# Attention by groups of four heads, V stationary in four column groups, most probability tiles multiplied in fp32

### Which function is being tuned?

```python
x = x + 0.5 * _L0_ffn_ref(_layernorm(x, axis=-1), ...)
x = x + _L0_attn_ref(_layernorm(x, axis=-1), ...)
x = x + 0.5 * _L0_ffn_ref(_layernorm(x, axis=-1), ...)
x = x + 0.5 * _L1_ffn_ref(_layernorm(x, axis=-1), ...)
x = x + _L1_attn_ref(_layernorm(x, axis=-1), ...)
x = x + 0.5 * _L1_ffn_ref(_layernorm(x, axis=-1), ...)

# _L0_attn_ref, for each sequence and head
scores = jnp.einsum('bhnd,bhmd->bhnm', q, k) / jnp.sqrt(jnp.float32(d))
weights = jax.nn.softmax(scores, axis=-1)
inter = jnp.einsum('bhnm,bhmd->bhnd', weights, v)
return inter @ Wo + bo

# _L1_attn_ref, the same with a causal mask
scores = jnp.einsum('bqhd,bkhd->bhqk', Q, K) / math.sqrt(D_K)
scores = jnp.where(causal, scores, -jnp.inf)
attn = jax.nn.softmax(scores, axis=-1)
```

### Which lines change?

Attention goes by groups of four heads, 16 groups per layer; a step is one tile of 128 keys against 512 queries, for all four heads. `scores` and `head_max` make the same tiles as before (row-maximum tiles of fewer than 512 keys are now packed, several heads to a bank and one reduce, in the causal layer). ScalarE takes the exponential once, as fp32, except in the steps with key tile 0 of each half of the queries, where the pair is split into two fp16 parts as before: the high part by ScalarE or GpSimd, the low part by GpSimd.

`values` swaps the operands: V is stationary, the probabilities move, 512 columns at a time. Each of the four heads has its own group of 32 columns of the array (`tile_position`) and its own 32 partitions of one PSUM bank. A split tile is multiplied with 25 columns of V parts, twice; every other tile with 9 columns of V in fp32, once. The output has head and value on the partitions; ScalarE copies a half's sums to SBUF (`keep_sums`) and TensorE turns them and adds the three parts by a product with a 0/1 matrix (`pick_sums`). Row maxima, their split and the division go by half group: 32 per layer, with four heads in each.

Row maxima run one group (four heads) ahead, values three steps behind. Loads are five per group from a new layout of the parts in DRAM. The loops are unrolled. Buffers were moved to make room.

```diff
-LAG = 2
-W_RING = 4
-RING = 4
-EXP_ROUND = 16
+QUAD = 4
+QUADS = HEADS // QUAD
+QPB = H // QUAD
+HQ = NKT // 2
+UW = QUAD * HQ
+LAG = 3
+QK_RING = 3
+WS_RING = 8
+WP_RING = 4
+SELW = QUAD * VF
...
+            self.steps = [(hf, kt) for hf in range(2) for kt in range(HQ * (hf + 1) if self.causal else NKT)]
+            self.NS = len(self.steps)
+            self.first = [self.steps.index((hf, 0)) for hf in range(2)]
+            self.last = [self.first[1] - 1, self.NS - 1]
+
+            self.split = [(s, p) for s, (hf, kt) in enumerate(self.steps) for p in range(2) if kt == 0]
+            self.NF = len(self.split)
+            self.by_act = [(s, p) for s, p in self.split if (s + p) % 2 == 0]
+
+            self.rows = [self.row_tiles(hf) for hf in range(2)]
+            self.M = [len(r) for r in self.rows]
+
+            self.turn_at = ((self.first[1] + LAG - 1) if self.causal else self.first[1] + 1, 1)
+    def row_tiles(self, hf):
+
+        out = []
+        for qt in range(HQ * hf, HQ * (hf + 1)):
+            keys = (qt + 1) * P if self.causal else N
+            for c in range(0, keys, BLK):
+                w = min(BLK, keys - c)
+                n = min(QUAD, BLK // w)
+                for h in range(0, QUAD, n):
+                    out.append((qt, c, w, h, n))
+        return out
...
+            def load(g):
+
+                b, r, own = g // QPB, g % QK_RING, slice(g % QPB * QUAD, (g % QPB + 1) * QUAD)
+                for hf in range(2):
+                    q_src = qp[b, :, hf, own, :].rearrange("p h t -> p (h t)")
+                    sp.dma_start(qs[0:KQ, r, hf, :, :].rearrange("p h t -> p (h t)"),
+                                 bcast(q_src, 0, PARTS)).then_inc(s.qk_in[r], 16)
                 for a in range(PARTS):
-                    sp.dma_start(ks[a * 24:(a + 1) * 24, r, :], bcast(k_src[a], 0, PARTS)).then_inc(s.qk_in[r], 16)
-                sp.dma_start(vr[:, r, :, :], v_src).then_inc(s.qk_in[r], 16)
...
+            def exps(g, step):
+                lo = s.lo(step)
+                for p in range(2):
+                    t = s.tile(g, step, p)
+
+                    act.wait_ge(s.st_done, t + 1)
+                    if t >= WS_RING:
+
+                        act.wait_ge(s.pv_done, (t - WS_RING) // 2 + 1)
+                    st = ps[:, 2 * p:2 * p + 2, lo:BLK]
+                    last = nc.scalar.activation(ws[t % WS_RING][:, :, lo:BLK], st, ACT.Exp, scale=s.scale)
+                    if (step, p) in s.by_act:
+                        f = s.split_no(g, step, p)
+                        if f >= WP_RING:
+
+                            act.wait_ge(s.pv_done, split_step(s, f - WP_RING) + 1)
+                        last = nc.scalar.activation(wp[:, 0, f % WP_RING, :, lo:BLK], st, ACT.Exp, scale=s.scale)
                     last.then_inc(s.exp_done, 1)
 
-            act.sem_inc(s.exp_done, 2)
-
-            with act.Fori(0, HEADS // EXP_ROUND) as i:
-                for r in range(EXP_ROUND):
-                    exps(i, r)
+            def keep_sums(g, hf):
+
+                u = 2 * g + hf
+                act.wait_ge(s.pv_done, g * s.NS + s.last[hf] + 1)
+                if u >= 2:
+                    act.wait_ge(s.sel_done, u - 1)
+                nc.scalar.copy(raw[:, hf, :], ps[:, 6 + hf, :]).then_inc(s.ev_done, 1)
+
...
+            def head_max(g, hf, m):
+
+                qt, c, w, h0, n = s.rows[hf][m]
+                r = g % QK_RING
+                k = g * (s.M[0] + s.M[1]) + hf * s.M[0] + m
+                if m == 0 and hf == 0:
+
+                    pe.wait_ge(s.qk_in[r], 16 * LOADS * (g // QK_RING + 1))
+                if k >= 2:
+
+                    pe.wait_ge(s.red_done, k - 1)
+                diag = s.causal and c + w == (qt + 1) * P
+                for a in range(n):
+                    mm = nc.tensor.matmul(ps[:, 4 + k % 2, a * w:(a + 1) * w],
+                                          qs[0:KQ, r, hf, h0 + a, qt % HQ * P:(qt % HQ + 1) * P],
+                                          ks[0:KQ, r, h0 + a, c:c + w], start=True, stop=not diag,
                                           skip_group_check=True)
                     if diag:
-                        mm = nc.tensor.matmul(ps[:, 2 * (g % 2) + m, lo:lo + P], ident_bf, maskT, start=False,
+                        mm = nc.tensor.matmul(ps[:, 4 + k % 2, (a + 1) * w - P:(a + 1) * w], ident_bf, maskS,
+                                              start=False, stop=True, skip_group_check=True)
+                mm.then_inc(s.sm_done, 1)
...
+            def scores(g, step, p):
+                t, (hf, kt), r = s.tile(g, step, p), s.steps[step], g % QK_RING
+                if kt == 0 and p == 0:
+
+                    pe.wait_ge(s.m_in[hf], 16 * PARTS * (g + 1))
+                if t >= 2:
+
+                    pe.wait_ge(s.exp_done, t - 1)
+                lo, diag = s.lo(step), s.diagonal(step)
+                for a in range(2):
+                    h = 2 * p + a
+                    mm = nc.tensor.matmul(ps[:, h, lo:BLK], ks[0:KM, r, h, kt * P:(kt + 1) * P],
+                                          qs[0:KM, r, hf, h, lo:BLK], start=True, stop=not diag,
+                                          skip_group_check=True)
+                    if diag:
+                        mm = nc.tensor.matmul(ps[:, h, lo:lo + P], ident_bf, maskT, start=False,
                                               stop=True, skip_group_check=True)
                 mm.then_inc(s.st_done, 1)
 
...
+            def values(g, step):
+
+                (hf, kt), lo = s.steps[step], s.lo(step)
+                if kt == 0:
+
+                    if g:
+                        pe.wait_ge(s.nrm_done, 2 * g - 1 + hf)
+
+                    if hf == 0:
+                        pe.wait_ge(s.mf_ready, 2 * g + 2)
+                    elif g + 1 < QUADS:
+                        pe.wait_ge(s.mf_ready, 2 * g + 3)
+
+                def out(h):
+                    return ps[h * 32:h * 32 + VW, 6 + hf, lo:BLK], ps[h * 32:h * 32 + VF, 6 + hf, lo:BLK]
+
+                def half_value(h, a):
+                    f = s.split_no(g, step, h // 2)
+                    return nc.tensor.matmul(out(h)[0], vall[:, g * QUAD + h, kt, :], wp[:, a, f % WP_RING, h % 2, lo:BLK],
+                                            start=kt == 0 and a == 0, stop=False, skip_group_check=True,
+                                            tile_position=(0, h * 32))
+
+                def full_value(h):
+                    t = s.tile(g, step, h // 2)
+                    return nc.tensor.matmul(out(h)[1], vfull[:, g * QUAD + h, kt, :], ws[t % WS_RING][:, h % 2, lo:BLK],
+                                            start=False, stop=step == s.last[hf], skip_group_check=True,
+                                            tile_position=(0, h * 32))
+
+                pe.wait_ge(s.exp_done, s.tile(g, step, 1) + 1)
+                if kt == 0:
+                    pe.wait_ge(s.lo_pool, s.split_no(g, step, 1) + 1)
+                    for a in range(2):
+                        for h in range(QUAD):
+                            mm = half_value(h, a)
+                else:
+                    for h in range(QUAD):
+                        mm = full_value(h)
                 mm.then_inc(s.pv_done, 1)
 
+            def pick_sums(g, hf):
+
+                pe.wait_ge(s.ev_done, 2 * g + hf + 1)
+                for qt in range(HQ):
+                    mm = nc.tensor.matmul(ps[:, 6 + hf, qt * SELW:(qt + 1) * SELW], raw[:, hf, qt * P:(qt + 1) * P],
+                                          pick, start=True, stop=True, skip_group_check=True)
+                mm.then_inc(s.sel_done, 1)
+
+            for hf in range(2):
+                for m in range(s.M[hf]):
+                    head_max(0, hf, m)
+                if hf == 0:
+                    turn_max(0, 0)
+            for g in range(QUADS):
+                for step in range(s.NS):
+                    for p in range(2):
+                        scores(g, step, p)
+                        if g + 1 < QUADS:
+                            for hf, m in s.rows_at(step, p):
+                                head_max(g + 1, hf, m)
+                    if step >= LAG:
+                        values(g, step - LAG)
+                    elif g:
+                        values(g - 1, s.NS + step - LAG)
+                    if step == s.turn_at[1]:
+                        turn_max(g, 1)
+                    if step == s.turn_at[0] and g + 1 < QUADS:
+                        turn_max(g + 1, 0)
+                    if g and step == s.last[1] - s.NS + LAG + 2:
+                        pick_sums(g - 1, 1)
+                    if step == s.last[0] + LAG + 2:
+                        pick_sums(g, 0)
+            for step in range(s.NS - LAG, s.NS):
+                values(QUADS - 1, step)
+            pick_sums(QUADS - 1, 1)
             L = int(s.kind[4])
             def project(j):
...
+            def low_part(g, step, p):
+
```

(155 more changed lines are left out.)

265 lines of the change are left out of this document (87 added, 178 removed).

### Where does the old version spend its time?

One profiled execution on the slowest core, in us unless ns is written; L12 is line 12 of the kernel. 1 busy time (PEld: TensorE's weight loads), 2 busy tenths in 40 slices (PEclk: granted clock), 3 DMA queues, 4 the chain that ended last, 5 costly groups with the idle time before them and its releaser, 6 DMA issues.

```text
span 3673.4 us, 68218 instructions
## 1 busy us (share of the span) xinstructions
PE 2399.5 (65%) x22153; PEld 1532.8 (42%) x22440; DVE 2480.5 (68%) x4251; ACT 1953.7 (53%) x3051; POOL 1854.5 (50%) x1732
## 2 busy tenths in 40 slices
PE   2674458878777777874783277556666666665484
PEld 2564123333333333334673266134344343444374
DVE  5304889999988888876304720668888888896602
ACT  1232228888888888882232122326666666665121
POOL 0574007777777777770573067014444444443174
PEclk9997758888988898885897588557777777776597
DMA  3354110000000000001354122210000000000123
GB/s 85 117 163 125 39 46 21 19 19 19 22 20 20 19 23 20 19 12 49 114 161 118 35 60 75 79 46 24 27 24 24 26 23 26 24 23 8 42 81 108
DMA packets 148344, 184.34 MB, mean 50 GB/s; under 512 B 40416, under 2 KB 106880, under 8 KB 148096
## 3 DMA queue, kind: packets, MB, share of 16 engines
q1 hardware_dynamic: 129792, 145.22, 13.2%
q0 software_dynamic: 18432, 37.79, 3.9%
HBM read 133.64 MB, written 41.94 MB: 48 GB/s over the span
## 4 chain that ended last, share of the span: by engine, by line
POOL 38%; issue 32%; DVE 14%; PE 9%; DMA 3%; ACT 1%; SPq 1%; POOLq 1%; DVEq 0%; ACTq 0%
POOL work L354 20%; POOL results L875 6%; POOL work L866 6%; POOL mp L906 3%; PE ps L654 2%; PE ps L666 2%; POOL mp L904 2%; DMA work<-tokens_in,token_of 1%; POOL mrest L905 1%; PE ps L611 1%; PE ps L599 1%; DVE xnT L1091 1%; DVE x L1146 1%; DVE var L961 1%; DVE mean L955 1%
## 5 line engine op out<-in xcount | busy, mean ns | idle before, releaser
L354 POOL TENSOR_TENSOR work<-work 128x1024 f16<-128x1024 f32 (+2 forms) x640 | 955.8, 1506 | 485.0 <-ACT work L574 483.7
L1258 DVE TENSOR_REDUCE rowmax<-ps 128x1 f32<-128x512 f32 (+3 forms) x1792 | 1055.3, 625 | 194.7 <-PE ps L742 155.5
L572 ACT ACTIVATE work<-ps 128x1024 f32<-128x1024 f32 (+4 forms) x1152 | 889.5, 772 | 451.1 <-PE ps L773 298.3
L574 ACT ACTIVATE work<-ps 128x1024 f16<-128x1024 f32 (+4 forms) x1152 | 893.0, 776 | 0.0
L742 PE MATMUL ps<-ks,qs 96*128 96x512 bf16 (+3 forms) x1792 | 690.6, 436 | 112.2 <-DVE rowmax L1258 71.0
L794 PE MATMUL ps<-vr,work 128*128 128x25 bf16 x12800 | 481.2, 178 | 412.4 <-POOL work L354 350.9
L794 PEld LDWEIGHTS ps<-vr,work 128*128 128x128 f16 x12800 | 423.4, 100 | 760.1 <-issue 276.9
L866 POOL DMA_INDIRECT work<-tokens_in,token_of x288 | 292.9, 1017 | 560.1 <-DVE row_of L1108 473.6
L769 PE MATMUL ps<-qs,ks 128*128 128x512 bf16 (+3 forms) x1505 | 549.5, 427 | 39.9 <-ACT work L574 11.6
L354 DVE TENSOR_TENSOR work<-work 128x1024 f16<-128x1024 f32 (+2 forms) x512 | 472.6, 944 | 43.8 <-ACT work L574 41.9
L904 POOL TENSOR_TENSOR mp<-mf,nil 8x128 bf16<-8x128 f32 x128 | 56.9, 445 | 618.7 <-DVE mf L1273 618.7
(11 more groups left out here) (185 smaller groups left out, 2519.9 us busy)
## 6 DMA issues: line engine op xcount, KB each, us to landing
wts<-in_experts SPq DMA_DIRECT2D x80, 578.0 KB, 3.9
qs<-q_parts SPq DMA_DIRECT2D x128, 144.0 KB
ks<-k_parts SPq DMA_DIRECT2D x384, 48.0 KB
work<-results SPq DMA_DIRECT2D x64, 256.0 KB, 5.2
tokens_in<-xn SPq DMA_DIRECT2D x4, 2048.0 KB, 9.0
wts<-in_experts SPq DMA_DIRECT2D x16, 512.0 KB
vr<-vall SPq DMA_DIRECT2D x128, 50.0 KB
q_parts<-parts SPq DMA_DIRECT2D x48, 128.0 KB, 2.4
```

Source lines behind the costliest of these rows:

```text
L354: last = engine.tensor_tensor(span_of(wp[:, 1, slot, :], m, lo, w), span_of(ws[:, slot, :], m, lo, w), span_of(wp[:, 0, slot, :], m, lo, w ...
L572: nc.scalar.activation(span_of(ws[:, slot, :], m, lo, w), st, ACT.Exp, scale=s.scale)
L574: last = nc.scalar.activation(span_of(wp[:, 0, slot, :], m, lo, w), st, ACT.Exp, scale=s.scale)
L1258: v.tensor_reduce(rowmax[:, r, c // BLK, q:q + 1], ps[:, 4 + m % 2, 0:w], AX.X, ALU.max).then_inc(s.red_done, 1)
```

### How long did it take before?

| Stretch of the trace | length, us | PE busy | DVE busy | ACT busy | POOL busy | granted PE clock |
|---|---|---|---|---|---|---|
| whole span | 3673.4 | 65% | 68% | 53% | 50% | |
| 800 to 1600, inside attention without mask | 800 | 633.13 us | 718.23 us | 693.29 us | 605.39 us | 0.88 |
| 2400 to 3300, mostly causal attention | 900 | 586.04 us | 766.17 us | 559.55 us | 401.05 us | 0.75 |

### What was predicted before the run?

Without mask, TensorE and VectorE were to bound, nearly equal and alternating; causal, TensorE at 7.7 us a head. Savings of 262 and 339 us, some 30 given back, made about 3,110; with some of the middle case 3,140, range 2,970 to 3,460.

### Did it help?

Faster: a run takes 6.3% less time than it did.

The changed kernel takes 3441.59 us, the median of four runs (3437.42 to 3453.55), against 3675.55 us for the kernel before in its four runs: ratio 0.9373, 95% interval 0.9337 to 0.9409. It is faster by 6.3%, inside the forecast range, but it gained 234 us where the point forecast said about 540.

A forecast was written before the change was run, and what follows sets the result against it.

The forecast's parts named there:

- Step 1: TensorE's fp32 value products: four heads' column groups stream at once, adding about 1.0 us to a step, 3.2 us in all.
- the slower case: Column groups run one after another: a step adds 3.6 us, 23 us a head unmasked, about 4,020 us; slower had chance 0.08.
- the middle one: Two fp32 passes overlap only between neighbours: five pass times, a step adds 2.5 us, total near 3,400; no chance given.
- Step 2: Layer without mask: VectorE about 11.6 and TensorE 12.7 us a head, alternating over two banks, about 13.3; 262 us saved.
- Step 3: Causal layer: VectorE over 7 us a head, TensorE 7.7, together about 9 instead of 14.3; 339 us saved.
- Step 4: TensorE's clock: no term for it; score tiles of 512 bf16 columns were priced at 0.27 us throughout.
- the subtractions and exponentials that fall away: Both attention layers: seven eighths of GpSimd's subtractions and nearly half of the exponentials removed, every reduce kept.

### Why the direction was right and the size wrong

**The main cause.** The changed kernel took 3441.6 us where 3,140 were forecast, and the layers saved 248 us together where the forecast had 601: 65 are missing in the layer without mask, 288 in the causal one. The change made TensorE, in both attention layers, the engine with the least idle time (busy for 721 and 677 us of 800, VectorE for 551 and 381), and so the time hangs on TensorE's clock and on gaps in its work. In the causal layer each group of four heads left TensorE idle for 6.2 to 7.4 us, waiting for the row maxima of the second half of the queries, and behind each such gap the granted clock was 0.50 for 25 to 38 us. That ate nearly all that the layer had gained: 930.3 us before, 879.1 after. With those maxima turned a few steps earlier and copied ahead of the group's loads, and no work changed, the gaps are gone, the clock in the layer is 1.00, the layer takes 588.7 us, and the kernel 3169.6 us instead of 3441.6.

**Step 1, the four column groups stream side by side: right.** The forecast took 1.02 us for one fp32 product of 512 columns from the mixture layers, and the same 1.02 us for four of them in four column groups. The trace of the changed kernel has all eight records of a step (four heads, two passes) in 1.04 us at full clock, and the next product starts 0.98 us after the first; one after another they would take about 4. The Trainium skill says so too: under Key Properties, its page TensorEngine Tiling (Array Packing) has tiles that "operate independently". Both the slower case (about 4,020 us) and the middle one (near 3,400, two passes that overlap only with a neighbour) fall with this, though 3,400 lies close to the measured time. A total near a rival's does not bear the rival out. The 3,400 is a slip besides: with 2.5 us added to a step the forecast's own terms give 18.6 us a head without mask and about 11.5 with it, and a total of about 3,600.

**Step 2, 13.3 us a head without mask: a term too small.** It came to 57.7 us a group, 14.4 a head, from 17.4; 197 us were gained in that layer, and not 262. The forecast rested on 11.6 us of VectorE and 12.7 of TensorE for each head, and allowed 0.6 for their taking turns. That 0.6 is the term that was mis-sized. A score tile of 512 columns takes 0.22 us at the full clock, not 0.27, so a step's eight score tiles and its value products come to 2.7 us, but a step takes 3.51: the other 0.8 us, some 3 us a head, is the turns. VectorE waits while TensorE makes score tiles and values (156.0 us in a stretch of 800), TensorE ahead of its row-maximum tiles, which have two banks (70.4 us). The price of a tile, too high by 0.05 us, hid about 1.6 us a head of this. Also left out were the products that turn the sums, which hold TensorE for 0.9 us twice a group, 0.45 us a head. A smaller part is the start: the first group's maxima, of four heads, hold up the layer's first scores by 45 us where it was 23, and 27 us are lost ahead of the two layers; the forecast had 30 for both.

**Step 3, 9 us a head in the causal layer: the step that failed.** It added up what each engine has to do, 7 us on VectorE and 7.7 on TensorE, and stopped there. The measured 54.3 us a group are 13.6 a head, and 51 us were saved where 339 were forecast. The sum itself came out right: without the gap a group takes 35.3 us, 8.8 a head, and 342 us are saved. So close a match is in part luck, for its price of a score tile was too high (0.27 us for 0.22), its value products too low (1.8 us a head, where its own prices give 2.1 to 2.3), and the products that turn the sums were left out. What was left out is the chain from a group's row maxima to its scores: turn, fetch, split on GpSimd, three copies, 10.9 us in all, of which 2 us are a wait behind GpSimd's subtraction of a split tile and 3.6 us a wait behind a later group's loads. The diff turned half 1's maxima after step 1 and used them in step 8 without a mask, but in step 4 with it, and there steps 2 and 3 have only 256 and 128 columns a head. This could be read from the diff and from the order of its steps.

**Step 4, the clock: not in the sum at all.** The price of a score tile was taken from a stretch at the 0.88 of the layer without mask. Of the 19.0 us that a causal group loses, 6.6 are the gap and 12.4, by subtraction, the clock behind it. Cutting the gap to 2.9 us by issuing the copies ahead of the loads gave back only the gap's own 3.6 us a group (3406.8 us in all); the clock stayed at 0.69. Making a gap of 4.06 us in each group of the layer without mask, where the clock had been 0.99, brought it down there too, to 0.91, and added 7.3 us a group (3553.4 us in all). The Trainium skill, TensorE: Matmul & The Clock Gate, What's actually happening, has the throttled state as the default and activity as what lifts it. The fall behind each gap agrees with that; the slow return, with TensorE busy all the time at 0.50, does not.

**What the fp32 products really buy.** The forecast put the gain down to the subtractions and exponentials that fall away. With all tiles split into two fp16 parts the layer without mask takes 75.8 us a group, more than the 69.6 of four heads before the change. With the low parts then left out altogether, GpSimd nearly idle and ScalarE at half its load, it still takes 75.8, because TensorE is busy without a break at a granted clock of 0.50. Each of these two kernels was run once. So in the layout with V stationary it is not the subtraction that sets the pace. At the clock of 0.50 that layer gains nothing; it gained only with the fp32 products, at 0.99.

**What stays open.** Why the clock comes back 5 to 11 us after a gap in the layer without mask and only after 25 to 38 in the causal one. In the first, fp32 products of full width follow the gap at once; in the second they have fewer columns, then come fp16 ones, and the clock rises at about 2562 us, some 9 us after the first fp32 product of full width (2553.49). That fits with the runs without fp32, but no run tried it for itself. Nor was it tried whether the 72 and 75 rows of the score products, instead of 128, have a part in it, or whether it is the type or the 9 columns instead of 25 that made the difference in the value products. Turning the maxima earlier without moving their copy was not run either.

### What carries over to other kernels?

When a change takes work off all engines but one, the price of a gap on that one can be more than its length (here 19.0 us a group for a gap of 6.6): look at the granted clock behind every recurring wait, and take away the wait rather than shorten it. A sum of busy times is a floor; write beside it, for each stage by itself, how long the chain from a result to its next user is and how many steps it has to hide in, most of all where a mask or an edge makes steps short. And issue a small copy that is waited for ahead of large loads that are not; here that order alone took 3.6 us off each gap.

### What did the hardware show that was not expected?

- TensorE was busy for 900 of 900 us and the granted clock was 0.50 throughout, with bf16 score products of 72 and 75 rows and fp16 value products of 25 columns. With one fp32 product of 9 columns in place of two fp16 ones the same layer was granted 0.99. A busy share of 100% did not bring the clock up. By the words of the Trainium skill on activity (TensorE: Matmul & The Clock Gate, What's actually happening) I would have expected the full clock in both; the measurement decides.
- A gap of 2.9 us on TensorE was followed by the half clock for as long as one of 6.3 us: about 30 us in the causal layer. After a gap of 4.06 us in the layer without mask it was 5 to 11 us.
- The clock also fell without a gap: in the changed kernel's layer without mask it was at 0.50 four times, for some 3 us each (740 to 742 us is in the first), while TensorE was never idle for more than about 0.3 us.
